# Preparation of the last attention: keys' low parts on GpSimd, values on ScalarE, first maxima through two pairs of banks

## What was changed

The low parts of keys 4 to 15 are made by GpSimd, from a full-precision copy (`KF`, twelve buffers) that ScalarE writes beside the high part. The values are copied out of PSUM by ScalarE, without their bias; that bias, which every query gets whole since the weights of a row sum to one, goes through the output product once (8 products at the start of ff1, `LastConstants.pe`) and is added to the output bias in X. Keys and values go round three banks (0 to 2) instead of four. The first 22 units of maxima alternate between banks 3 and 4 and banks 6 and 7. The queries of job 1 are projected ahead of key 4, instead of behind the values' sixth product. The maxima of job 1 follow those of job 0 at once. GpSimd adds the bias to X behind its twelve low parts, instead of ahead of everything.

```diff
--- before.py
+++ after.py
@@ -28,7 +28,7 @@
     ("f1s1", 4), ("f1s2", 4), ("f1h1", 4), ("f1h2", 4), ("f1s3", 128),
     ("cxb", 1), ("czb", 1), ("invdt", 1), ("Dp", 1), ("bout", 128), ("acol", 16),
     ("qks", 256), ("lg", 2), ("lb", 2), ("fb1", 12), ("fb2", 256),
-    ("scal", 1), ("qb", 16), ("kb", 4), ("vb", 256), ("ob", 128),
+    ("scal", 1), ("qb", 16), ("kb", 4), ("vbc", 4), ("ob", 128),
     ("f3s1", 4), ("f3s2", 4), ("f3h1", 4), ("f3h2", 4), ("f3s3", 128),
 ]
 OFF, NC = {}, 0
@@ -2254,6 +2254,8 @@
     def pe(self, e):
         k, PS = self.k, self.k.PS
         self.begin.meet(e)
+        if self.const:
+            self.const.pe(e)
         self.xt.pe(e)
         for b in range(NB):
             self.xt.ready(e, b)
@@ -2374,14 +2376,25 @@
 class LastConstants:
 
 
+
     def __init__(self, k, ld):
         self.k, self.ld = k, ld
         self.wkv, self.WK2 = k.W1[:, 1024:1536], k.W1[:, 4608:5120]
         self.SC, self.QBS = k.SX[:, 0:8], k.SX[:, 8:16]
         self.scale = self.SC[:, 5:6]
-        self.onvector = k.counter("l3_consts_vector", 3)
+        self.OB = k.W2[:, 0:128]
+        self.ow = k.W1[:, 1536:2560].rearrange("p (k f) -> p k f", k=8)
+        self.ofvalues = k.counter("l3_consts_tensor", 1)
+        self.onvector = k.counter("l3_consts_vector", 4)
         self.onscalar = k.counter("l3_consts_scalar", 2)
         self.onpool = k.counter("l3_consts_pool", 6)
+
+    def pe(self, e):
+        k = self.k
+        e.wait_ge(*self.ld.l3w(16))
+        for p in range(8):
+            i = e.matmul(k.bank(7, 128), k.c("vbc", p // 2, p // 2 + 1).broadcast_to([P, P]), self.ow[:, p, :], start=p == 0, stop=p == 7)
+        i.then_inc(self.ofvalues.sem)
 
     def act(self, e):
         SC = self.SC
@@ -2396,6 +2409,8 @@
         e.tensor_scalar(SC[:, 0:1], p, -1.0, None, ALU.mult).then_inc(self.onvector.sem)
         e.wait_ge(*self.onvector(2))
         e.tensor_tensor(SC[:, 1:2], SC[:, 0:1], p, ALU.min).then_inc(self.onvector.sem)
+        e.wait_ge(*self.ofvalues(1))
+        e.tensor_tensor(self.OB, self.k.bank(7, 128), self.k.c("ob"), ALU.add).then_inc(self.onvector.sem)
 
     def pool(self, e):
         k, SC, done = self.k, self.SC, self.onpool
@@ -2451,6 +2466,8 @@
         self.QL = [wk(17152 + i * 256, 256).bitcast(F16) for i in range(3)]
         self.MX = [wk(17920 + i * 256, 256).bitcast(BF16) for i in range(2)]
         self.OU = wk(18432, 512)
+
+        self.KF = [wk(8192 + i * 512, 512) for i in range(12)]
         self.QF = [wk(18944 + i * 512, 512) for i in range(2)]
         self.part = wk(19968, 64).bitcast(BF16)
         self.RC = k.XB[:, :, :].rearrange("p t f -> p (t f)")
@@ -2469,7 +2486,9 @@
         self.const_part = k.counter("l3_part", 1)
         self.kproj = k.counter("l3_k_proj", 16)
         self.khigh = k.counter("l3_k_high", 16)
-        self.klow = k.counter("l3_k_low", 16)
+        self.kfull = k.counter("l3_k_full", 12)
+        self.klow0 = k.counter("l3_k_low_vector", 4)
+        self.klow1 = k.counter("l3_k_low_gpsimd", 12)
         self.vproj = k.counter("l3_v_proj", 16)
         self.v = k.counter("l3_v", 16)
         self.qproj = k.counter("l3_q_proj", 32)
@@ -2507,16 +2526,26 @@
         ahead = 2 * self.AHEAD
         return [(ji + 1, s + m + 16 - ahead) if s < ahead else (ji + 2, s + m - ahead) for m in range(2)]
 
+
+
+
+    AHEAD_UNITS = 16 + 6
+
     def group_free(self, e, n):
 
-        m = n - 4
+        m = n - 3
         if m < 0:
             return
-        if m < 16:
+        if m < 4:
             e.wait_ge(*self.khigh(m + 1))
-            e.wait_ge(*self.klow(m + 1))
+            e.wait_ge(*self.klow0(m + 1))
+        elif m < 16:
+            e.wait_ge(*self.kfull(m - 3))
         else:
             e.wait_ge(*self.v(m - 15))
+
+    def max_bank(self, n_):
+        return 3 if n_ < self.AHEAD_UNITS and n_ % 2 else 6
 
 
 
@@ -2527,18 +2556,19 @@
         for n in range(4):
             self.pe_keys(e, n)
         self.pe_project(e, 0)
+        self.pe_project(e, 1)
         for n in range(4, 32):
             self.pe_keys(e, n) if n < 16 else self.pe_values(e, n - 16)
             if n < 20:
                 self.pe_max(e, 0, n - 4)
-            elif n == 20:
-                self.pe_row(e, 0)
-            elif n == 21:
-                self.pe_project(e, 1)
-            elif n >= 26:
-                self.pe_max(e, 1, n - 26)
-        e.wait_ge(*self.klow(16))
+            elif n < 26:
+                self.pe_max(e, 1, n - 20)
+                if n == 22:
+                    self.pe_row(e, 0)
+        e.wait_ge(*self.klow0(4))
+        e.wait_ge(*self.klow1(12))
         e.wait_ge(*self.v(16))
+        e.wait_ge(*self.maxes(self.AHEAD_UNITS))
         e.wait_ge(*self.const_part(1))
         for ji in range(32):
             for g in range(self.GROUPS):
@@ -2569,21 +2599,22 @@
     def pe_keys(self, e, n):
         k, g, b = self.k, n // 4, n % 4
         self.group_free(e, n)
-        e.matmul(k.bank(n % 4), self.const.WK2[:, g * 128:(g + 1) * 128], k.XT[:, b * 512:(b + 1) * 512], start=True, stop=True).then_inc(self.kproj.sem)
+        e.matmul(k.bank(n % 3), self.const.WK2[:, g * 128:(g + 1) * 128], k.XT[:, b * 512:(b + 1) * 512], start=True, stop=True).then_inc(self.kproj.sem)
 
     def pe_values(self, e, t):
         k, n = self.k, 16 + t
         self.group_free(e, n)
-        e.matmul(k.bank(n % 4, 256), k.XT[:, t * 128:(t + 1) * 128], self.wv, start=True, stop=True).then_inc(self.vproj.sem)
+        e.matmul(k.bank(n % 3, 256), k.XT[:, t * 128:(t + 1) * 128], self.wv, start=True, stop=True).then_inc(self.vproj.sem)
 
     def pe_project(self, e, ji):
+
 
         k = self.k
         b, p = self.JOBS[ji]
         if ji == 1:
+            e.wait_ge(*self.qf(1))
+        elif ji == 2:
             e.wait_ge(*self.rows(1))
-        elif ji == 2:
-            e.wait_ge(*self.qf(2))
         elif ji:
             e.wait_ge(*self.dcopy(ji - 2))
         e.matmul(k.bank(5), self.wq[:, p * 128:(p + 1) * 128], k.XT[:, b * 512:(b + 1) * 512], start=True, stop=True).then_inc(self.qproj.sem)
@@ -2598,17 +2629,18 @@
             e.wait_ge(*self.qhigh(ji + 1))
             if not ji:
                 e.wait_ge(*self.khigh(4))
-        if n_:
+        bk = self.max_bank(n_)
+        if 2 <= n_ < self.AHEAD_UNITS:
+            e.wait_ge(*self.maxes(n_ - 1))
+        elif n_ >= 2:
             e.wait_ge(*self.maxes(n_))
-        e.matmul(k.bank(6), q[0:64, ts_], self.KH[0:64, g, ks], start=True, stop=True)
-        e.matmul(k.bank(7), q[64:128, ts_], self.KH[64:128, g, ks], start=True, stop=True).then_inc(self.maxs.sem)
+        e.matmul(k.bank(bk), q[0:64, ts_], self.KH[0:64, g, ks], start=True, stop=True)
+        e.matmul(k.bank(bk + 1), q[64:128, ts_], self.KH[64:128, g, ks], start=True, stop=True).then_inc(self.maxs.sem)
 
     def pe_row(self, e, ji):
         k, PS = self.k, self.k.PS
         e.wait_ge(*self.top(ji + 1))
-        if ji == 0:
-            e.wait_ge(*self.qf(1))
-        elif ji + 1 < 32:
+        if ji + 1 < 32:
             e.wait_ge(*self.qf(ji + 2))
         else:
             e.wait_ge(*self.dcopy(30))
@@ -2687,13 +2719,11 @@
         for n in range(4):
             self.act_keys(e, n)
         self.act_project(e, 0)
+        self.act_project(e, 1)
         for n in range(4, 32):
-            if n < 16:
-                self.act_keys(e, n)
-            elif n == 20:
+            self.act_keys(e, n) if n < 16 else self.act_values(e, n - 16)
+            if n == 22:
                 self.act_row(e, 0)
-            elif n == 21:
-                self.act_project(e, 1)
         for ji in range(32):
             for g in range(self.GROUPS):
                 self.act_exp(e, ji, 2 * g)
@@ -2709,10 +2739,18 @@
         self.act_output(e, 31)
 
     def act_keys(self, e, n):
-        k, c, g, b, bk = self.k, self.k.c, n // 4, n % 4, n % 4
-        s_ = slice(b * 512, (b + 1) * 512)
+        k, c, g, b, bk = self.k, self.k.c, n // 4, n % 4, n % 3
+        s_, bias = slice(b * 512, (b + 1) * 512), c("kb", g, g + 1)
         e.wait_ge(*self.kproj(n + 1))
-        e.activation(self.KH[:, g, s_], k.bank(bk), ACT.Identity, bias=c("kb", g, g + 1)).then_inc(self.khigh.sem)
+        e.activation(self.KH[:, g, s_], k.bank(bk), ACT.Identity, bias=bias).then_inc(self.khigh.sem)
+        if g:
+            e.activation(self.KF[n - 4], k.bank(bk), ACT.Identity, bias=bias).then_inc(self.kfull.sem)
+
+    def act_values(self, e, t):
+
+        k, n = self.k, 16 + t
+        e.wait_ge(*self.vproj(t + 1))
+        e.activation(self.V[:, t, :, :], k.bank(n % 3, 256).rearrange("p (g d) -> p g d", g=4), ACT.Copy).then_inc(self.v.sem)
 
     def act_project(self, e, ji):
 
@@ -2782,16 +2820,13 @@
         for n in range(4):
             self.dve_keys(e, n)
         self.dve_low(e, 0)
-        for n in range(4, 32):
-            self.dve_keys(e, n) if n < 16 else self.dve_values(e, n - 16)
-            if n < 20:
-                self.dve_max(e, 0, n - 4)
```

(32 more changed lines are left out.)

## The computation

```python
def _L3_attn_ref(hidden_states, scaling, qkv_w, qkv_b, o_w, o_b):
    B, S, _ = hidden_states.shape
    H, KV, D = (16, 4, 64)
    rep = H // KV
    qkv = hidden_states @ qkv_w.T + qkv_b
    xq, xk, xv = jnp.split(qkv, [H * D, H * D + KV * D], axis=-1)
    ...
    scale = R_SOFTPLUS_0 / jnp.sqrt(jnp.float32(D)) * jax.nn.softplus(scaling)
    xq = xq * scale[None, None, None, :]
    xk = jnp.repeat(xk, rep, axis=2)
    xv = jnp.repeat(xv, rep, axis=2)
    scores = jnp.einsum('bqhd,bkhd->bhqk', xq, xk)
    probs = jax.nn.softmax(scores.astype(jnp.float32), axis=-1).astype(xq.dtype)
    out = jnp.einsum('bhqk,bkhd->bqhd', probs, xv)
    out = out.reshape(B, S, H * D)
    return out @ o_w.T + o_b
```

## The kernel as it stood

| what | value |
|---|---|
| median of 3 runs | 2725.47 us |
| profiled execution, its own time | 2723.75 us |
| its span in the trace | 2722.0 us |
| mean granted TensorE clock | 0.959 |
| TensorE busy | 2437.7 us (90%) |
| VectorE busy | 2028.1 us (75%) |
| ScalarE busy | 1438.3 us (53%) |
| GpSimd busy | 1052.0 us (39%) |
| chain that ended last | PE 62%, DVE 28%, issue 6%, ACT 3% |

### Profiler output for the unedited kernel

How to read it: one execution, slowest core, us unless ns; L and a number is a source line. 1 busy time by engine, 2 the same in 40 slices (tenths; PEclk the granted TensorE clock), 3 DMA queues, 4 the chain that set the end, 5 groups by cost and what they waited for, 6 DMA issues and landing times.

```text
span 2722.0 us, 40185 instructions
## 1 busy us (share of the span) xinstructions
PE 2437.7 (90%) x14958; PEld 1138.5 (42%) x14958; DVE 2028.1 (75%) x3139; ACT 1438.3 (53%) x2501; POOL 1052.0 (39%) x664
## 2 busy tenths in 40 slices
PE   6799985988868977896879999999999999999897
PEld 4444444453335654664423333333333333333344
DVE  7887776427879965996578888788878887788542
ACT  5576651627647753775335555455545554455462
POOL 1011110406845531554015555455545555455430
PEclk9899988999989999999899999999999999999999
DMA  5000000010000000000100000000000000000000
GB/s 210 0 1 1 1 1 14 41 42 1 31 16 1 2 32 1 1 1 17 43 1 9 9 5 9 9 9 9 9 5 9 9 9 9 9 9 5 9 1 16
DMA packets 21119, 42.12 MB, mean 15 GB/s; under 512 B 10494, under 2 KB 12670, under 8 KB 19644
## 3 DMA queue, kind: packets, MB, share of 16 engines
q1 hardware_dynamic: 20924, 39.55, 4.1%
HBM read 35.09 MB, written 4.45 MB: 15 GB/s over the span
## 4 chain that ended last, share of the span: by engine, by line
PE 62%; DVE 28%; issue 6%; ACT 3%; POOL 0%; DMA 0%; DVEq 0%; POOLq 0%; ACTq 0%; SPq 0%
PE PS L2642 13%; PE PS L2633 12%; PE PS L1239 6%; DVE NR L2846 5%; PE PS L2603 5%; DVE W L2864 2%; DVE WK L2191 2%; PE PS L673 2%; PE PS L674 2%; PE PS L672 2%; DVE NR L274 2%; PE PS L1221 2%; DVE WK L2167 2%; DVE WK L271 1%; DVE WK L2174 1%
## 5 line engine op out<-in xcount | busy, mean ns | idle before, releaser
L2846 DVE TENSOR_REDUCE NR<-PS 128x2 f32<-128x1024 f32 x512 | 626.1, 1223 | 208.6 <-PE PS L2604 208.5
L2742 ACT ACTIVATE WK<-PS 128x1024 f32<-128x1024 f32 x512 | 496.6, 1022 | 486.0 <-PE PS L2633 411.1
L2917 POOL TENSOR_TENSOR W<-W,WK 128x1024 f32<-128x1024 f32 x224 | 527.2, 2353 | 477.0 <-DVE W L2864 408.0
L2642 PE MATMUL PS<-WK,W 128*64 128x512 f32 x2048 | 494.1, 603 | 0.0
L2633 PE MATMUL PS<-WK 64*128 64x512 f16 (+1 forms) x4096 | 484.0, 376 | 0.0
L2864 DVE TENSOR_TENSOR W<-W,WK 128x1024 f32<-128x1024 f32 x224 | 283.8, 1267 | 14.7 <-ACT WK L2742 14.6
L2633 PEld LDWEIGHTS PS<-WK 64*128 64x128 f16 (+1 forms) x4096 | 198.9, 94 | 219.3 <-ACT WK L2742 6.5
L2642 PEld LDWEIGHTS PS<-WK,W 128*64 128x64 f32 x2048 | 124.1, 136 | 249.2 <-issue 173.3
L2603 PE MATMUL PS<-WK 64*128 64x512 f16 x512 | 196.2, 383 | 30.5 <-DVE NR L2846 28.9
L2604 PE MATMUL PS<-WK 64*128 64x512 f16 x512 | 196.2, 383 | 0.0
L2206 POOL TENSOR_TENSOR WK<-WK,W 128x512 f32<-128x512 f32 x64 | 113.3, 1792 | 176.1 <-DVE WK L2151 93.8
(11 more groups left out here) (368 smaller groups left out, 4269.9 us busy)
## 6 DMA issues: line engine op xcount, KB each, us to landing
XB<-l_rdens SPq DMA_DIRECT2D x62, 128.0 KB, 2.8
W<-in_mw SPq DMA_DIRECT2D x8, 512.0 KB, 12.2
W<-in_l2w SPq DMA_DIRECT2D x1, 3114.0 KB, 11.5
W<-in_f1w SPq DMA_DIRECT2D x1, 2816.0 KB, 18.8
W<-in_l3w SPq DMA_DIRECT2D x1, 2816.0 KB, 9.8
W<-in_f3w SPq DMA_DIRECT2D x1, 2816.0 KB, 10.3
W<-in_mw SPq DMA_DIRECT2D x8, 256.0 KB, 12.4
la_second_tables<-W SPq DMA_DIRECT2D x1, 2048.0 KB, 6.2
```

The lines of the kernel that those rows point to most:

```text
L2642: m = e.matmul(k.PS[64 * i:64 * i + 64, 4, :], self.V[:, kt, g, :], self.PTB[kt // 2 % 2][:, kt % 2, i, :], start=kt == 0, stop=kt == NT - 1)
L2742: e.activation(self.PTB[kt // 2 % 2][:, kt % 2, :, :], self.k.PS[:, 2 * (kt % 2):2 * (kt % 2) + 2, :], ACT.Exp, scale=1.0 / 64).then_inc(s ...
L2846: e.tensor_reduce(self.PM[ji % 2][:, u // 4, :, u % 4], self.k.PS[:, 6:8, :], AX.X, ALU.max).then_inc(self.maxes.sem)
L2917: e.tensor_tensor(ac, ac, p, ALU.add).then_inc(self.acc1.sem)
```

## Measured

New time over old: 0.9943, so faster.

The changed kernel takes 2710.93 us (median of 4 runs, 2705.38 to 2712.15) beside 2725.41 us for the kernel before. The ratio is 0.9943, with a 95% interval of 0.9927 to 0.9958, so it is faster by 11.4 to 19.9 us. The profiled execution took 2712.15 us, its span is 2710.4 us, and the mean granted clock is 0.959 as before.

A forecast was written before the change was run, and what follows sets the result against it. Bound taken: the last attention's preparation, overlapped by nothing, with VectorE holding the chain and the maxima's single bank pair causing waits. Terms: -18 + 2 + 1 = -15 to -16 us, giving 2709.5 us, range 2703 to 2718.

The forecast's parts named there:

- 18 us won in the preparation of the last attention: Last attention's preparation: scores start near 1384 us instead of 1402.22 us, 18 us earlier; the main loop behind keeps the gain.
- 2 us lost to eight products in ff1: Start of ff1, ahead of its transposes: eight float32 products of two passes each add about 2 us on the chain.
- 1 us lost to a lower clock: Around the values in the preparation: 1 us allowed for a lower clock.
- VectorE's sum: Preparation, VectorE: only 22 reductions of 1.22 us remain, 26.9 us, from about 1355 us to 1382 us.
- The step that named VectorE as the limit throughout: Preparation: ScalarE is about as fast as VectorE takes its units, and a key's product of 1.12 us is shorter.
- A key in two passes: Preparation, ScalarE: two passes of 0.69 us a key, 12 x 1.38 = 16.5 us, about as fast as VectorE's units.
- A low part: Preparation, GpSimd: about 1.2 us each, 14 us for twelve, staying inside the stretch with the bias on X.
- The opposite case of the prediction: Preparation: GpSimd's low parts take 4.2 us each, scores wait until 1406 us, time 2731.5 us; chance of slower 0.03.
- The first reduction: Start of the maxima: expected at about 1355 us, a little later than the 1353.71 us before.
- The projection for job 1: Ahead of key 4: it waits until ScalarE has emptied bank 5 at 1352.4 us, so maxima start a little later.

## Looking back

### Why the prediction was right, and which of its steps missed

The forecast was 2709.5 us, made of 18 us won in the preparation of the last attention, 2 us lost to eight products in ff1, the stage ahead of it, and 1 us lost to a lower clock. The kernel took 2710.93 us, by a ratio of 0.9943. The three terms add up to 15 us, which from 2725.47 us gives 2710.5 us; the 2709.5 us take 16 us.

**The main cause.** The preparation, from the first product of keys to the first scores, went from 58.2 us (57.7 us in a second profile) to 38.35 us. Two things that hold each other up were removed together: work of VectorE between the reductions, and the single pair of banks that made a reduction and the next product take turns. A unit of maxima here is a product of TensorE into a pair of banks and VectorE's reduction of that pair; low parts are the fp16 remainders of the keys. Four kernels with the new order of the work, with low parts and values on VectorE or off it and one or two pairs of banks, give this table:

| low parts and values on VectorE | pairs of banks | stretch, us | us a unit, with keys / with values | clock beside values | time against before |
|---|---|---|---|---|---|
| yes | one | 56.64 | 2.07 / 1.72 to 1.94 | 0.72 | 1.0007 (0.9998 to 1.0017) |
| no | one | 51.84 | 1.72 / 1.72 to 1.94 | 0.66 | 1.0 (0.9988 to 1.0012) |
| yes | two | 48.98 | 1.79 / 1.46 | 1.00 | 0.9975 (0.9966 to 0.9985) |
| no | two | 38.35 | 1.375 / 1.15 | 1.00 | 0.9943 (0.9927 to 0.9958) |

Alone, the second pair saves 7.7 us of the stretch and the lighter VectorE 4.8 us; together they save 18.3 us, 5.8 us more than the sum. With one pair a value's copy on VectorE costs nothing, since VectorE waits for TensorE there anyway (1.72 us a unit with it and without it, at full clock), and only with two pairs does its removal show (1.46 against 1.15 us). Some of the gain is the clock. By an estimate from the units at either clock (1.93 and 1.72 us) and from the last values' products (4.55 us, and 2.86 us at full clock), the low clock cost the first of these kernels about 1.5 us and the second about 3 us. The remaining 1.3 us, from 57.95 us (the mean of two profiles of the kernel before) to 56.64 us, hold the new order, the three banks and the faster first keys, and were not taken apart.

**VectorE's sum.** The prediction took 22 reductions of 1.22 us, 26.9 us, as what is left on the path, and scores 29 us behind the first reduction. Measured are 29.8 us. The step that named VectorE as the limit throughout missed: over the twelve units with keys TensorE sets the pace. Timeline of the changed kernel:

```profile
1369.84 0.39 PE L2637 MATMUL PS<-WK 64*128 64x512 f16 x1
...
1370.16 1.13 PE L2602 MATMUL PS<-XT,W 128*128 128x512 f32 x2
...
1371.21 0.39 PE L2637 MATMUL PS<-WK 64*128 64x512 f16 x1
...
1373.03 1.23 DVE L2876 TENSOR_REDUCE NR<-PS 128x2 f32<-128x1024 f32 x1 [0.15 <-PE PS L2638]
...
1374.40 1.23 DVE L2876 TENSOR_REDUCE NR<-PS 128x2 f32<-128x1024 f32 x1 [0.15 <-PE PS L2638]
```

From one unit's product to the next 1371.21 - 1369.84 = 1.37 us pass, with a key's two passes between them and no idle time on TensorE, and the reductions follow at 1.37 us too. Only beside the values do reductions start 1.15 us apart. The two misses offset each other in part: 12 x 1.375 + 10 x 1.15 = 28.0 us, where the prediction had 26.9 us. TensorE stood still once in the part with the keys, for 0.18 us, behind VectorE's low part of the second projection.

**ScalarE and GpSimd.** A key in two passes was put at 1.38 us. Where keys had queued up, ScalarE took 1.13 us from one to the next (1360.54, 1361.67 and 1362.81 us), less than TensorE's 1.37 us, so it limits nothing. A low part was put at 1.2 us and takes 1.17 us; the twelve are done at 1377.9 us, twelve microseconds ahead of the scores. This step held. The opposite case of the prediction, 4.2 us for a low part, rests on no row and is shown by no run; it would have put the time at 2731.5 us.

**The start.** The first reduction was expected 11 us behind the first product of keys and came 8.6 us behind it. The projection for job 1 did hold TensorE up until ScalarE had emptied its bank, for 1.5 us, as foreseen. But the first four keys ran at full clock, eight passes in 3.85 us instead of 6.06. All six profiles with the new order have that, and both of the kernel before have a clock of 0.60 and 0.65 in the six microseconds from the first key on. In all eight profiles the clock is at 0.50 while TensorE transposes for the layer norm ahead of the keys, after 6.06 us without work. It was back at 1.00 about 1 us ahead of the first key in the six, and 4 to 5 us behind it in the two. Why is open; taking out the products in ff1, after which TensorE's program up to there is that of the kernel before, did not change it. So these 2 us of the gain may be scatter and not the change's.

**The clock.** The prediction charged 1 us for a lower clock around the values, and there the sign was wrong. Before, the clock was 0.80 in that part, in both profiles; with the denser schedule it stayed at 1.00. The Trainium skill (TensorE: Matmul & The Clock Gate, "What's actually happening") says that the gate opens to 2.4 GHz on recent activity and falls back to 1.2 GHz by default. The traces agree in kind: at equal work the two kernels with one pair of banks, where TensorE waits in each unit, fell to 0.66 and 0.72 beside the values, and the two with a second pair kept 1.00. A wait alone does not lower the clock, though: with two pairs and the low parts and values on VectorE, TensorE was busy 11.19 of 16.00 us beside the values, and the clock stayed at 1.00.

**ff1.** Eight float32 products ahead of the transposes were priced at 2 us, wholly on the path. The stretch to the first product of keys grew from 70.7 to 72.7 us, and with the products left out it was 70.6 us. Over all profiles it is 70.1 to 70.7 us without the products (three) and 72.7 to 73.2 us with them (five), 2.5 us apart in the mean. This step held, a little short.

**The whole.** From these stretches the change is worth 57.95 - 38.35 = 19.6 us, less 2.5 us in ff1 and less 0.5 us behind the first scores, about 17 us, or about 15 us if the first keys' clock is scatter. The forecast had 18 us, less 2 us in ff1 and 1 us for the clock. That the time came within 1.5 us of it owes something to luck: the preparation won more, the clock cost nothing in it, and ff1 cost more than was written. The measured 14.5 us has an interval of 11.4 to 19.9 us, and the same schedule with a table of constants of the old width measured 0.9936 (0.9920 to 0.9953). Executions of one kernel spread widely beside that (2719.63 to 2730.26 us in 19 runs of the kernel before), and the unchanged code ahead of ff1 alone ended anywhere from 1272.0 to 1279.1 us in eight profiles; the first pair of traces by itself gives 11.6 us.

### What to carry to other kernels

When two engines take turns on one buffer, moving work off one of them and giving them a second buffer are each worth less alone than together (here 7.7 and 4.8 us against 18.3 us); price them together, by the row of the engine that is left as the limit, and then ask which engine that is in each part (here TensorE at 1.37 us a unit beside keys, VectorE at 1.15 us beside values). Removing waits of TensorE can also pay through the clock (here 0.80 before and 1.00 after beside the values): look up the granted clock of the stretch before charging or crediting it. Work placed at the head of a stage, ahead of its first transposes, costs its full length there (2 us for eight small float32 products), so it takes a share of what it saves elsewhere.

### What the runs showed of the hardware

A subtraction of VectorE with both inputs in SBUF was held up by GpSimd. The first and second projection's low part in the changed kernel, with the GpSimd instruction that ran beside the second:

```profile
1358.01 0.69 DVE L2867 TENSOR_TENSOR WK<-WK 128x512 f16<-128x512 f32 x1 [0.86 <-ACT WK L2764]
...
1364.18 1.15 POOL L2928 TENSOR_TENSOR WK<-WK 128x512 f16<-128x512 f32 x1
1364.28 1.61 DVE L2867 TENSOR_TENSOR WK<-WK 128x512 f16<-128x512 f32 x1
```

Alone it took 0.69 us. Beside a subtraction of GpSimd that had started 0.10 us earlier it took 1.61 us, its own time and nearly all of the other's. With the keys' low parts on VectorE, and nothing on GpSimd beside it, the second one took 0.68 us. VectorE's reductions out of PSUM stayed at 1.22 us on average through all twelve of GpSimd's low parts. The Trainium skill (SBUF — State Buffer, "Who interferes with whom") says that a tensor_tensor with both inputs in SBUF contends with GpSimd's reads, that the ports they share are an exclusive lock, and that a tensor_reduce never contends on trn2; both measurements agree.

GpSimd's addition on X, 128 x 2048 elements with one row broadcast, took 3.81 us in the kernel before, where the row came from the table of constants, and 4.52 us in the changed kernel, where it came from another tensor. The tensor alone does not decide it: with the row from the table of constants the same shape took 3.81 us in two places of the kernel before and 4.50 to 4.52 us in four. Nor does the place: from the other tensor, at its old place beside the first keys, it took 4.52 us. What does is open; it was on no path.
